# Two graph edge sums: keys and values as fp16 halves, spread over both sums, and the dense adjacency kept in DRAM for the second

**Profile.** How to read it: one execution, slowest core, us unless ns; L and a number is a source line. 1 busy time by engine, 2 the same in 40 slices (tenths; PEclk the granted TensorE clock), 3 DMA queues, 4 the chain that set the end, 5 groups by cost and what they waited for, 6 DMA issues and landing times. The chain is left out here.

```text
span 4276.7 us, 71608 instructions
## 1 busy us (share of the span) xinstructions
PE 3107.2 (73%) x22118; PEld 2209.0 (52%) x22119; DVE 2700.5 (63%) x8804; ACT 1316.2 (31%) x2899; POOL 1586.9 (37%) x1664
## 2 busy tenths in 40 slices
PE   2542888888598878848107888218999997799798
PEld 1440454555356555638106777115777676567444
DVE  6957777766335977757413444658988774578544
ACT  1201122232133122213013333125555442233554
POOL 1011555554101777732371111465555443233000
PEclk9655799999898999978558999558999998799899
DMA  4103323222202333344441111373333223211000
GB/s 131 74 29 138 92 85 88 86 83 78 69 6 90 104 106 103 106 148 152 151 137 67 64 63 65 123 253 116 102 98 92 81 85 125 74 44 42 23 26 26
DMA packets 238461, 387.43 MB, mean 91 GB/s; under 512 B 33889, under 2 KB 180786, under 8 KB 236563
## 3 DMA queue, kind: packets, MB, share of 16 engines
q0 software_dynamic: 71904, 196.05, 15.4%
q1 hardware_dynamic: 155448, 174.41, 12.3%
q10 hardware_dynamic: 10876, 14.02, 1.0%
HBM read 292.64 MB, written 91.71 MB: 90 GB/s over the span
## 5 line engine op out<-in xcount | busy, mean ns | idle before, releaser
L1020 POOL DMA_INDIRECT xnT<-xn_table,src_i x392 | 374.3, 955 | 405.2 <-PE psum L870 207.8
L1020 POOL DMA_INDIRECT scr<-xn_table,src_i x392 | 373.3, 952 | 340.9 <-PE psum L870 222.9
L1020 POOL DMA_INDIRECT scr<-h_table,src_i x392 | 378.1, 964 | 323.4 <-issue 321.8
L870 PE MATMUL psum<-scr 128*128 128x128 f16 (+1 forms) x4312 | 390.4, 251 | 56.9 <-issue 44.3
L870 PEld LDWEIGHTS psum<-scr 128*128 128x128 f16 (+2 forms) x4312 | 368.3, 140 | 97.0 <-issue 66.7
L609 DVE TENSOR_SCALAR scr<-iota,scr 128x128 f16<-128x128 bf16 x1420 | 376.7, 275 | 35.1 <-PE psum L649 24.9
L610 DVE TENSOR_SCALAR scr<-expert_scores,scr 128x98 f16<-128x98 f16 (+3 forms) x1420 | 398.1, 290 | 0.0
L649 PE MATMUL psum<-scr 128*128 128x98 f16 (+3 forms) x1420 | 253.0, 250 | 125.5 <-DVE scr L610 104.6
L743 ACT ACTIVATE scr<-scr,agg 128x128 f16<-128x128 f16 x710 | 253.3, 396 | 74.0 <-DVE scr L726 67.6
L649 PEld LDWEIGHTS psum<-scr 128*128 128x128 f16 x1420 | 126.7, 99 | 283.2 <-DVE scr L610 201.0
L634 ACT ACTIVATE agg<-psum 128x392 f16<-128x392 f32 x208 | 103.3, 497 | 509.3 <-PE psum L649 509.3
(11 more groups left out here) (469 smaller groups left out, 7042.7 us busy)
## 6 DMA issues: line engine op xcount, KB each, us to landing
scr<-expert_rows SPq DMA_DIRECT2D x106, 128.0 KB, 2.1
expert_results<-scr POOLq DMA_DIRECT2D x106, 128.0 KB, 2.1
scr<-xnT_table SPq DMA_DIRECT2D x98, 128.0 KB
xnT<-xnT_table SPq DMA_DIRECT2D x2, 5376.0 KB, 22.3
agg<-in_L_ffn_W SPq DMA_DIRECT2D x16, 512.0 KB, 9.5
x_table<-scr SPq DMA_DIRECT2D x14, 512.0 KB, 3.3
xn_table<-scr SPq DMA_DIRECT2D x14, 512.0 KB, 4.5
scr<-xn_table SPq DMA_DIRECT2D x14, 512.0 KB, 4.0
```

The source lines that it names most:

```text
L870: last = pe.matmul(bank[b][:, s, :], lhs, hot[:, hot_b, t, :], start=(t == 0 and n == 0), stop=(t == CT - 1 and n == pieces - 1))
L1020: g.indirect_dma_start(out=rows[:, u, t, :], out_offset=None, in_=table, in_offset=bass.IndirectOffsetOnAxis(ap=index(t), axis=0)).then_in ...
```

**Timings so far.**

| | us |
|---|---|
| three runs | 4265.24, 4273.79, 4279.39 (median 4273.79) |
| the profiled execution | 4278.33 |
| its span, first to last instruction | 4276.7 |
| first sum, from the first gather to the last keys-times-values product | 410.2 to 1119.4 |
| `fold_attention` and the load of the next weights | 1120.4 to 1162.0 |
| second sum, first gather to last window | 1366.6 to 1871.6 |

**Task.**

```python
xn = _layernorm(x)                                   # x: (6250, 256); 100000 edges src -> dst, sorted by dst
x = x + gnn(xn, edges) + mix(xn)
# gnn: twice  agg[n] = sum over edges into n of norm * h[src];  between them h = relu(batchnorm(agg @ W1.T)) @ W2.T
# mix:
q, k, v = split(xn @ Wqkv.T)                         # 8 heads of 64
k, v = _inst_norm_lastdim(k), _inst_norm_lastdim(v)  # mean 0, variance 1 over each head's 64
dots = einsum('bhnd,bhne->bhde', k, v)               # a sum over all 6250 nodes
out = einsum('bhnd,bhde->bhne', q, dots) / n         # then @ Wout.T + bout
# second layer: a third edge sum, weighted by w(edge) and divided by wsum[n] = sum of w over the edges into n
```

**Modification.** Keys and values: the centred weights and each node tile are split into two fp16 halves, and three fp16 products stand for one fp32 product, so a tile has 12 products of 512 columns in place of four fp32 ones. A tile now takes four chunks (`turn` is 4): PE makes the former tile's dots and the new products at step 0, ACT squares and takes the high half of the next tile at step 1, DVE sums the squares and takes the low half at step 2, and scales the keys at step 3. Tiles 0 to 23 are worked off in the first sum, 24 to 48 in the second. The split weights are stored in DRAM and loaded for the second sum, and the first sum's `dots` are kept in `m0` until `fold_attention`, which now stands behind `gather_second`. The scaling of `agg` by the degrees goes to the end of `gather_first`.

Adjacency: in the first sum ACT issues a store of each finished tile (1568 KB); the second sum has `StoredDense` in place of `Dense`: ACT issues the loads, and no one-hots, counts or copies are made. Ring and one-hot buffers of the second sum are one shorter (four and three).

Edge weights: the three bf16 parts are three columns of one stationary operand, so a chunk has four products in place of 12, and three rows of sums come out, which `second_norm` adds up.

```diff
@@ Dense.scalar @@
+            if self.kept:
+                a.wait_ge(self.kept[tile % 2], tile // 2 * 16)
         a.activation(self.adjacency[:, tile % 2, :, q * BN:(q + 1) * BN],
...
+        if self.kept and q == BPT - 1:
+            a.wait_ge(self.taken, (tile + 1) * BPT)
+            a.dma_start(self.c.adjacency_tab[tile], self.adjacency[:, tile % 2, :, :].rearrange("p h n -> p (h n)")
+                        ).then_inc(self.kept[tile % 2], 16)
@@ class StoredDense @@
+    def load(self, a, tile):
+        a.dma_start(self.adjacency[:, tile % 2, :, :].rearrange("p h n -> p (h n)"), self.c.adjacency_tab[tile]
+                    ).then_inc(self.loaded[tile % 2], 16)
+    def scalar(self, a, t):
+        tile, q = divmod(t, BPT)
+        if t == 0:
+            self.load(a, 0)
+            self.load(a, 1)
+        elif q == 0 and tile + 1 < DT:
+            a.wait_ge(self.sliced, tile)
+            self.load(a, tile + 1)
...
+            if q == 0:
+                pe.wait_ge(self.loaded[tile % 2], 16 * (tile // 2 + 1))
+            for h in range(HI * q // BPT, HI * (q + 1) // BPT):
+                last = pe.matmul(self.bank(tile), self.adjacency[:, tile % 2, h, :], self.x16[:, h, :], start=(h == 0),
+                                 stop=(h == HI - 1))
@@ products @@
+            if what == "weight":
+                for t in range(CT):
+                    last = pe.matmul(bank[b][0:3, s, :], weight(t), hot[:, hot_b, t, :], start=(t == 0), stop=(t == CT - 1))
+                continue
@@ class KeysAndValues, tensor, step 0 @@
+            pe.wait_ge(self.tile_low, i + 1)
+            for half in range(2):
+                for k in range(2):
+                    for n, (wp, xp) in enumerate(self.PARTS):
+                        ins = pe.matmul(self.c.psum[:, 2 + half, :], self.tile16[:, xp, k, :],
+                                        self.wkv16[:, wp, k, half * 512:(half + 1) * 512], start=(k == 0 and n == 0),
+                                        stop=(k == 1 and n == 2))
@@ gather_first, before the sum @@
+            a.activation(wkv16[:, 0, :, :], wkv, ACT.Copy, scale=WS).then_inc(centred, 1)
...
+            v.scalar_tensor_tensor(wkv16[:, 1, :, :], wkv, WS, wkv16[:, 0, :, :], ALU.mult, ALU.subtract).then_inc(centred, 1)
+            v.wait_ge(side.tile_high, 1)
+            side.split_low(v)
@@ gather_first, behind the sum @@
+            sp.wait_ge(kept, 16)
+            sp.dma_start(c.agg[:, 2, :], c.dis_row.partition_broadcast(P)).then_inc(dis_loaded, 16)
...
+            v.tensor_copy(c.m0.rearrange(flat), side.sums)
+            v.wait_ge(dis_loaded, 16)
+            for k in range(2):
+                v.tensor_tensor(c.agg[:, k, :], c.agg[:, k, :], c.agg[:, 2, :], ALU.mult)
@@ gather_second @@
-    hot, rows = part.take([HOTS, CT, W], F16), part.take([RING, CT, 2 * D], F16)
+    hot, rows = part.take([HOTS - 1, CT, W], F16), part.take([RING - 1, CT, 2 * D], F16)
+    side = KeysAndValues(c, "kv2", KV_FIRST, NT - KV_FIRST, wkv16, tile, tile16, sq, kv, var, roots)
...
+            sp.dma_start(wkv16.rearrange("p a b c -> p (a b c)"), c.wkv_tab).then_inc(done, 16)
+            side.load(sp, 0)
@@ PHASES @@
-PHASES = (make_constants, prepare_edges, count_degrees, list_edges, scale_by_degrees, gather_first, fold_attention, first_conv,
-          gather_second, first_layer_sum, route, send_to_experts, experts, second_norm, gather_third,
+PHASES = (make_constants, prepare_edges, count_degrees, list_edges, scale_by_degrees, gather_first, first_conv,
+          gather_second, fold_attention, first_layer_sum, route, send_to_experts, experts, second_norm, gather_third,
```

More of the change, by code:

```diff
@@ L35 @@
 EPS = 1e-5
+HEADS0, DH0 = 8, 64
 ET = 784
@@ L559, with __init__ @@
     loads = True
[L561 removed]
+    def __init__(self, c, name, x16, adjacency, lists, place_hot, code_hot, n_chunks, ring, keeps=False):
         self.c, self.x16, self.ring = c, x16, ring
+        self.kept = [c.sem(f"{name}_tiles_kept{b}") for b in range(2)] if keeps else None
         self.adjacency, self.lists = adjacency, lists
@@ L780 @@
 class Side:
-    turn, steps = 2, 0
+    turn, steps, tiles = 2, 0, NT
     def first(self, pe):
@@ L878, in add_window @@
         return v.tensor_tensor(window, window, bank[b], ALU.add)
+    n_steps = side.tiles * side.turn + side.steps
     def side_steps(k):
[L882 to L885, removed]
+        if n_steps > n_chunks:
+            now = range(k * n_steps // n_chunks, (k + 1) * n_steps // n_chunks)
+        else:
+            now = range(k, min(k + 1, n_steps))
+        for j in now:
+            i, u = divmod(j, side.turn)
+            yield i, u, i < side.tiles, i > 0
     def side_alone(engine, act):
@@ L892, in side_alone @@
         turns(0, True, False, side.turn)
-        with engine.Fori(1, NT - 1) as i:
+        with engine.Fori(1, side.tiles - 1) as i:
             turns(i, True, True, side.turn)
-        turns(NT - 1, True, True, side.turn)
-        turns(NT, False, True, side.steps)
+        turns(side.tiles - 1, True, True, side.turn)
+        turns(side.tiles, False, True, side.steps)
     with nc.Block() as block:
@@ L985, in _ @@
             pe.sem_inc(summed, HEAD)
+            if "weight" in slots:
+                for b in range(2):
+                    pe.matmul(bank[b][:, slots.index("weight"), :], c.zeros[:], c.zeros[:, 0:W], start=True, stop=True)
             side.first(pe)
@@ L997, in _ @@
                     products(pe, k % 2, k % ring, k % hots,
[L998 to L1002, removed]
+                             lambda t: parts[:, :, k * CT + t]).then_inc(summed, 1)
+                    for step in side_steps(k):
+                        side.tensor(pe, *step)
             with pe.Else():
@@ L1040, in _ @@
             with a.If(is_slow < 1):
-                for k in range(max(n_chunks, NT * side.turn + side.steps)):
+                for k in range(n_chunks):
                     for t in dense.turns(k) if dense else ():
                         dense.scalar(a, t)
-                    if side_steps(k):
-                        side.scalar(a, *side_steps(k))
+                    for step in side_steps(k):
+                        side.scalar(a, *step)
+                if dense:
+                    dense.scalar_last(a)
             with a.Else():
```

301 lines of the change are left out of this document (203 added, 98 removed).

**Outcome.** The kernel now needs 3.8% less time.

The changed kernel takes 4105.06 us (median of 4 runs, 4104.44 to 4106.56), the kernel before 4269.51 beside it: ratio 0.9618, 95% interval 0.9605 to 0.9631. The forecast was 4116 us. The profiled execution is one of the 4104.44 us, span 4102.8.

The account below looks back on a forecast made before the run. DVE's busy time and waits were taken to bound the first sum, POOL's gathers the second. 4278.3 - 169 + 5.0 - 10.9 + 14.5 + 2 + 1 = 4120.9, less 4.5 for the median: 4116 us, range 4073 to 4185.

Parts of the forecast that it names:

- First sum, DVE's account: First edge sum: DVE's busy time 441.7 us plus kept waits 86.8 and a new wait 12 make 540 us, a gain of 169.
- the wait at the squares: First sum, L1538: DVE's 138.7 us of waiting for ACT before the sum of the squares goes; under 15 us expected.
- The new wait at PE's side step: First sum: DVE waits while PE does a tile's 4.4 us in one piece; 0 to 105 us, taken as 12.
- rival 2: First sum: PE's 4.4 us step empties DVE's work; 560 to 634 us, kernel about 4165; chance 0.15.
- Rival 1: First sum: POOL binds it too, as the kept waits shrink; 505 to 520 us, kernel 4081 to 4096; chance 0.25.
- the floor of 505: First sum: cannot go below POOL's 505 us, the second sum's stretch; a gain of 204 at most.
- Stores and loads at 0: Both sums: 13 adjacency tiles of 6.5 us each stored, then loaded, cost 0; 85 us kept as the far end.
- Second sum unchanged: Second sum: POOL's 392 gathers stay, so the stretch stays at 505 us; 500 to 510 was the sign of being right.
- The 15 us that I had worked out from DVE's share and two rows: Second sum: possible gain if less DVE work made POOL's gathers some 39 ns faster; none was taken.
- Around the sums: Outside the sums: +5.0 before the first, -10.9 after it, +2 before the second, +14.5 for the fold, +1 for the last dots and additions.
- The fold at 14.5: Behind the second sum: `fold_attention`, weights 5.0, work 9.2 and 0.3 us, adds 14.5 us that nothing covers.
- Rivals 3 and 4: 3: wait moves, first sum 690 us or more, kernel 4266, chance 0.04; 4: PE at half clock, about 4410, chance 0.04.

**Why the prediction was right.**

- **First sum, DVE's account** (540 forecast, 539.8 measured). That the wait at the squares goes is shown, and that it was a cause by its return (82.1 us, the sum 55 longer) and by the change of order in the kernel before (54 shorter). My argument for DVE, that its busy time and its waits add up to the stretch, showed nothing: they do on every engine. And that the total came out to within a microsecond is luck: DVE's busy time was 14 us lower than my 441.7, in the main since I had left in two small instructions of each tile that moved (0.20 and 0.17 us) and taken 0.5 for a low half that takes 0.42; the waits were 13 higher, 112 in place of 98.8.
- **The new wait at PE's side step.** Sized at 12 us; DVE's wait for PE's counts is 29.5 (L614). The sign of rival 2 is there, at a quarter of its 105.
- **Rival 1, POOL as the first sum's bound**, was not reached at 24 tiles (35.3 us of waiting for PE), and nearly is at 4, with 504.7 us: the floor of 505 that I took from the second sum came out, and the way to it was to move more tiles.
- **Stores and loads at 0**: borne out for both sums with the stored adjacency alone, and with the ring of four by the changed kernel's second sum, where POOL waits 2.1 us for PE. A tile took 6.3 us to store and 7.5 to load, near the 6.5 that I had taken.
- **Second sum unchanged**: right in its cause, shown by the 381.2 us with fewer gathers, and 6.4 us off in size, POOL's mean having gone from 964 to 948 ns. At 498.6 it lies just under the 500 to 510 that I had named as a sign. The 15 us that I had worked out from DVE's share and two rows did not come, and loading DVE again did not bring the 964 back. The Trainium skill, GPSIMD Engine Reference, Key points, says that GpSimd shares its SBUF interfaces with VectorE, in contention with some of DVE's instructions; for these gathers no run shows more than the 2 or 3 ns above.
- **Around the sums**: within 2 us each. The fold at 14.5 was 16.3.
- **Rivals 3 and 4**: the wait did not move, and PE's granted clock was 0.88 and 0.90 in the sums, far from 0.59.

The forecast missed the median by 10.9 us. Of these, 4.3 lie in the kernel before, whose median went from 4273.79 with three runs to 4269.51 with four. The gain itself was 164.4 us in place of 157.8; the 6.7 between them are about the second sum's 6.4. The 10.9 us of the table's last row are not part of it: they belong to the two profiled executions, whose difference, 173.9 us, is larger than that of the medians.

**What to carry to other kernels.**

A wait is worth what it costs the engine that sets the pace: of 138 us at one line, the 116 that a change of order took away were worth 54 us in the first sum, while 136 us at the same step cost the second 1 us. Find the stage that stands at a fixed pace, such as POOL's gathers here, and move work into it until it begins to answer; here half was far too cautious, and 45 of 49 tiles fitted into the second sum. Where an engine must wait for a result, ask for it one step later before making the work cheaper: the order gave 55 us, the cheaper format 7 to 10.

**What the hardware showed that was not expected.**

- Two fp32 multiplications from SBUF, one on DVE and one on POOL, took 17.8 us in place of 13.3, as if one behind the other: 6.7, 8.9 and 2.2 us in turn. Sharing cost 4.5 us.
- The same 3126 matmul records of the second sum were 404 us busy at 498.6 us and 367 at 381.2, with granted clocks of 0.90 and 0.98.
- A gather of 128 rows of 1 KB takes POOL 946 to 951 ns and 0.30 us to the next, in every kernel whose second sum loads its adjacency, with DVE busy there for anything from 138 to 303 us.
